# A second tile table: five expert tiles and six shared blocks placed ahead of the last batch's routing

## The chip, the cores and the metric

One core of a Trainium2 chip runs the kernel. The metric is device time in microseconds (us), lower is better. TensorE (PE in the profile) multiplies, VectorE (DVE), ScalarE (ACT) and GpSimd (POOL) do elementwise work, and SyncE (SP) issues most of the DMAs; POOL issues the indirect ones.

## The reference

The input has 4 batches of 256 tokens of 256 features. What is computed, cut to what matters here:

```
h = layernorm(x) * (1 + ca) + sa                       # modulation from c
x = x + ga * attention(h)                              # 16 heads, chunks of 32 keys chosen per token
h = layernorm(x) * (1 + cb) + sb
scores = sigmoid(h @ gate_w.T); top 2 of 8 experts, weights normalised, times 2.5
routed = sum over the two experts of weight * (silu(h @ w1[e]) * (h @ w3[e])) @ w2[e]
shared = (silu(h @ sw1) * (h @ sw3)) @ sw2
x = x + gb * (routed + shared)
```

## The kernel before, in words

Every engine has its own program, written out by hand; semaphores order them. Attention runs batch by batch. Each call of `iteration(b, ...)` (one on each of PE, DVE, ACT and POOL) works on batch b's four key heads and, between them, on the head of the next batch and the tail of the one before: residual (`x2`), layer norm (`x2_norm`, `h2`), gate and top 2 (`gate`), rank of each token among its expert's tokens and its slot (`route`), scatter of the rows (`slot_rows`). The last iteration, b = 3, has no next batch. In it ScalarE also rounds the weights of experts 6 to 8 (`w_high`) and POOL subtracts to get their low halves (`w_low`, L505 to L508, called from L517 to L528 with `range(6, E + 1)`).

An expert's tokens lie one after another in an HBM buffer of 128-row tiles (`h2_slots`). A matrix product of the feed-forward part is three products of high and low halves. One unit, q, is a block of 128 tokens: `hidden(q)` (PE, 6 matmuls of 352 columns), `tanh` (ACT), `gated` (DVE), `turn_g` (PE, 2 transposes), `g_high` (ACT), `g_low` (DVE), `down` (PE, 6 matmuls of 256 columns), `y_take` (ACT). Units 0 to 7 are the shared expert on the 8 token blocks; units 8 to 30 are the 23 tiles of the routed experts (`TILES`, as many as can be needed). A routed tile is loaded by SP (`f_xr`, L381), turned by PE (`turn_x`) and split by ACT and DVE (`x_high`, `x_low`), two units ahead.

Which rows and which expert a tile has is only known when all four batches are routed. DVE's `table` (L1206 to L1221) works it out from the counts (`base_row`), PE turns the result (L1708), `table_row` (L1226) puts it into `t_row`, and SP and PE read its 23 values into registers (L373, L1715). So after the last iteration the shared units 0 to 7 run between the steps of batch 3's tail (L1249 to L1275 on DVE, L1681 to L1711 on PE, L747 to L766 on ACT), and the loop over the 23 tiles starts after the table (L1720).

Outputs of the tiles go to HBM by SP (`store`, 8 tiles behind the loads; `f_yrow` has four buffers). `DONE[b]` is the number of tiles that must be stored before batch b's rows can be gathered: 11, 15, 19 and 23. POOL gathers with four indirect DMAs per batch (L548 to L556). Then DVE weighs and sums (`routed`), PE turns back (`back`), DVE adds the residual (`finish`), SP writes the batch (`result`). For batches 0 and 1 these steps stand inside the tile loop, for 2 and 3 behind it.

Of the kernel before, what the change touches and what calls it, by code (L numbers as in the profile page):

```python
# [12 lines left out]
P = 128  # L13
B = 4
# [23 lines left out]
DONE = [(b + 1) * 2 * NT + E - 1 for b in range(B)]  # L38
YLAG = 8
POOL_CONSTS = 29  # L40
# [6 lines left out]
TAB_STEPS = 17  # L47
ROUTE_CONSTS = 20
# [51 lines left out]
def build(nc, x, xT, wq, wk, wv, wr, wl, wo, gains_d, gains_hd, gains_rd, gateT, cT, wmod, wffn, out):  # L100
    with ExitStack() as top:
# [34 lines left out]
        with ExitStack() as early:  # L136
            w_o, qT = sb("w_o", [P, H, D], F32, early), sb("qT", [P, HKV, NI, G, S], F32, early)
        f_xr = sb("f_xr", [P, 4, D])
        f_xhi, f_xlo = sb("f_xhi", [P, 2, KF, P], F32R), sb("f_xlo", [P, 2, KF, P], F32R)
        f_yrow, f_yg = sb("f_yrow", [P, 4, D]), sb("f_yg", [P, 2, 2, NT, D])  # L140
# [6 lines left out]
        with ExitStack() as early:  # L147
# [9 lines left out]
        sb("gap3", [P, 1220])  # L157
        t_row = sb("t_row", [2, TILES], I32)
# [51 lines left out]
        d_sc = sb("d_sc", [P, 2, COLS])  # L210
# [8 lines left out]
        ld_xr, st_y = [sem(f"ld_xr{i}") for i in range(4)], [sem(f"st_y{i}") for i in range(4)]  # L219
        ld_yg = [sem(f"ld_yg{b}") for b in range(B)]  # L220
# [6 lines left out]
        route_const, tab_steps, tab_prod, hT_prod, h_ready, h0_taken, hsq_ready, base_ready, stat_prod, rows_prod, s_steps = (  # L227
            sem(n) for n in ("route_const", "tab_steps", "tab_prod", "hT_prod", "h_ready", "h0_taken", "hsq_ready", "base_ready", "stat_prod", "rows_prod", "s_steps"))
# [46 lines left out]
        f_whi, f_wlo = tiles("f_whi"), tiles("f_wlo")  # L275
        f_hu, f_gT, f_xT, f_dn, f_back = (tiles(n) for n in ("f_hu", "f_gT", "f_xT", "f_dn", "f_back"))
        f_tanh, f_gh, f_xh, f_y = (tiles(n) for n in ("f_tanh", "f_gh", "f_xh", "f_y"))
        f_gate, f_gl, f_xl = tiles("f_gate", ("a", "g")), tiles("f_gl"), tiles("f_xl")
        f_sum, f_fin = tiles("f_sum", [f"{k}{t}" for k in range(2) for t in range(NT)]), tiles("f_fin")
        f_pad = sem("f_pad")  # L280
# [22 lines left out]
        def tile_of(q):  # L303

            return divmod(q, NT) if q < STAT else None

        def x_bank(q):

            return (R0, 0)[q % 2]

        def g_bank(q):

            return R1 if q < STAT else (R1, 1)[q % 2]
# [8 lines left out]
        def _(sp):  # L322
# [40 lines left out]
            def store(j):  # L363
                sp.wait_ge(*f_y.at(STAT + j, "done"))
                sp.dma_start(ys_tiles[bass.ds(row[j], 1), :, :].rearrange("o p d -> (o p) d"), f_yrow[:, j % 4, :]).then_inc(st_y[j % 4], 16)

            def result(b):
                sp.wait_ge(*f_fin.at(2 * b + 1, "done"))
                sp.dma_start(out.rearrange("(k p) b l -> p k b l", p=P)[:, :, b, :], f_out[:, :, b, :]).then_inc(st_out, 16)

            sp.wait_ge(st_zero_y, 16 * (E + 1))
            sp.wait_ge(tab_steps, TAB_STEPS)
            _, row = nc.values_load_multi_w_load_instructions(  # L373
                t_row[0:1, :], engines=[mybir.EngineType.SP], min_val=0, max_val=SLOTS // P - 1,
                skip_runtime_bounds_check_because="the row of a tile is a prefix sum of counts that add up to at most TILES tiles")
            sp.wait_ge(st_rows, 16 * 2 * NT * B)
            for j in range(TILES + YLAG):
                if j < TILES:
                    if j >= 4:
                        sp.wait_ge(*f_xT.at(j - 4, "done"))  # L380
                    sp.dma_start(f_xr[:, j % 4, :], xs_tiles[bass.ds(row[j], 1), :, :].rearrange("o p d -> (o p) d")).then_inc(ld_xr[j % 4], 16)  # L381
# [6 lines left out]
            sp.wait_ge(st_out, 16 * B)  # L388
# [10 lines left out]
        def _(pool):  # L399
# [148 lines left out]
            for b in range(B):  # L548
                for i in range(4):
                    pool.wait_ge(st_y[i], 16 * len(range(i, DONE[b], 4)))  # L550
                if b >= 2:
                    pool.wait_ge(*f_sum.at(b - 2, f"1{NT - 1}"))
# [1215 lines left out]
```

## Time and profile before

| | us |
|---|---|
| device time, median of 3 runs | 418.31 (416.59 to 420.84) |
| device time of the profiled execution | 418.28 |
| span of the profiled execution, first to last instruction | 416.6 |
| PE busy, share of the span | 362.5 (87%) |
| DVE busy | 256.4 (62%) |
| ACT busy | 181.5 (44%) |
| POOL busy | 108.8 (26%) |

All times of instructions below are in us from the start of the span. The span leaves out 1.7 us of the device time of the same execution. An x behind a number counts instructions; the bracket at the end of a row is the idle time of the engine ahead of it and who ended it.

### The profile page before, as it was taken

The numbers are of one execution on the slowest core, as the hardware profiler recorded it, in microseconds if no ns is written. First come the engines' busy times: TensorE is split into PE (matmuls) and PEld (weight loads), VectorE is DVE, ScalarE is ACT, GpSimd is POOL, SyncE is SP. The second block draws the span as 40 slices with busy tenths as digits, with TensorE's granted clock in tenths as the row PEclk, the third lists the DMA queues.
The fourth block names the chain that finished last, engine by engine and source line by source line (L and its number), as shares of the span: only waits on it lengthen the run. The fifth ranks groups of instructions, "written<-read, shape, count | busy, mean of one in ns | idle before, by whom it ended". The sixth has DMA issues, their size and how long they took to land.

```text
span 416.6 us, 6743 instructions
## 1 busy us (share of the span) xinstructions
PE 362.5 (87%) x2131; PEld 305.4 (73%) x2131; DVE 256.4 (62%) x830; ACT 181.5 (44%) x441; POOL 108.8 (26%) x157
## 2 busy tenths in 40 slices
PE   7986989999999999999999999877867859999831
PEld 7675876788788678787688787766756748999820
DVE  4579156766168799265698364799166435666742
ACT  2442323876524655434654534743312314655410
POOL 6001101418162113142113132155401210003461
PEclk9999688999999999999999999997996757999985
DMA  7990001999997000010000003200100022445442
GB/s 208 411 359 10 0 2 40 350 384 356 340 345 242 1 2 0 2 38 15 0 1 2 0 27 115 91 0 1 52 0 1 18 85 78 126 128 163 132 138 76
DMA packets 35490, 45.18 MB, mean 108 GB/s; under 512 B 3328, under 2 KB 31744, under 8 KB 35200
## 3 DMA queue, kind: packets, MB, share of 16 engines
q1 hardware_dynamic: 33920, 40.56, 28.7%
q0 software_dynamic: 1536, 4.20, 3.3%
q8 instruction: 18, 0.29, 0.3%
q14 instruction: 16, 0.13, 0.1%
HBM read 19.71 MB, written 25.03 MB: 107 GB/s over the span
## 4 chain that ended last, share of the span: by engine, by line
PE 58%; DVE 19%; issue 7%; ACT 6%; DMA 5%; POOL 2%; SPq 1%; POOLq 0%; DVEq 0%; ACTq 0%
PE banks L1301 52%; PE banks L1446 3%; DMA f_yg<-y_slots,idx 3%; DMA w_q<-wq 2%; PE banks L1647 2%; POOL f_yg L555 1%; DVE smax L997 1%; ACT ao L638 1%; DVE nw L796 1%; DVE nw L797 1%; ACT d_sc L625 1%; PE banks L1656 1%; DVE tail L1051 1%; ACT qT L606 1%; DVE wpair L1012 1%
## 5 line engine op out<-in xcount | busy, mean ns | idle before, releaser
L1301 PE MATMUL banks<-hcur,w_q 128*128 128x224 f32 x256 | 55.6, 368 | 5.1 <-ACT qT L606 3.3
L1301 PEld LDWEIGHTS banks<-hcur,w_q 128*128 128x128 f32 x256 | 47.8, 194 | 10.9 <-ACT qT L606 6.6
L1301 PE MATMUL banks<-ao,w_o 128*128 128x224 f32 x256 | 51.7, 355 | 0.6 <-ACT ao L638 0.6
L395 POOL TENSOR_TENSOR d_sc<-d_sc,wpair 128x512 f32<-128x512 f32 x16 | 22.6, 1415 | 108.1 <-DVE wpair L1012 108.1
L1301 PEld LDWEIGHTS banks<-ao,w_o 128*128 128x128 f32 x256 | 48.0, 192 | 2.7 <-issue 1.4
L625 ACT ACTIVATE d_sc<-d_sc,rnq 128x224 f32<-128x224 f32 (+6 forms) x112 | 34.5, 395 | 28.7 <-DVE rnq L798 18.2
L631 ACT ACTIVATE pt<-banks 128x512 f32<-128x512 f32 (+1 forms) x48 | 21.9, 527 | 38.3 <-PE banks L1446 38.3
L1301 PE MATMUL banks<-pt,v_sb 128*128 128x384 f32 (+1 forms) x96 | 37.1, 522 | 0.9 <-ACT pt L631 0.9
L1301 PE MATMUL banks<-w_kv,hcur 128*128 128x512 f32 (+1 forms) x96 | 34.9, 504 | 0.4 <-ACT hcur L572 0.4
L605 ACT ACTIVATE q_sq<-banks 128x448 f32<-128x448 f32 x32 | 17.4, 543 | 40.8 <-PE banks L1301 40.7
L1301 PEld LDWEIGHTS banks<-kT,qT 128*128 128x128 f32 x224 | 32.4, 196 | 2.6 <-DVE qeps L891 1.4
L1301 PE MATMUL banks<-kT,qT 128*128 128x224 f32 (+6 forms) x224 | 32.7, 299 | 1.6 <-DVE qeps L891 1.3
L555 POOL DMA_INDIRECT f_yg<-y_slots,idx x16 | 16.3, 1020 | 56.0 <-issue 47.0
L1301 PE MATMUL banks<-w_ffn,f_ghi 128*128 (+1 forms) x124 | 29.3, 330 | 1.2 <-ACT f_yrow L745 0.7
L1301 PEld LDWEIGHTS banks<-pt,v_sb 128*128 128x128 f32 x96 | 17.9, 190 | 14.5 <-issue 10.2
L1446 PE MATMUL banks<-ident,d_sc 128*128 128x128 f32 (+3 forms) x160 | 21.8, 285 | 6.1 <-POOL d_sc L395 6.0
L1301 PEld LDWEIGHTS banks<-w_kv,hcur 128*128 128x128 f32 x96 | 15.8, 196 | 12.5 <-issue 10.9
L1008 DVE TENSOR_REDUCE ssum<-d_sc 128x16 f32<-128x512 f32 (+1 forms) x32 | 18.9, 612 | 9.6 <-ACT d_sc L625 9.6
L507 POOL TENSOR_TENSOR w_ffn<-w_raw,w_ffn 128x1216 fp32r<-128x1216 f32 x9 | 24.7, 2759 | 0.0
L1446 PEld LDWEIGHTS banks<-ident,d_sc 128*128 128x128 f32 (+3 forms) x160 | 18.6, 138 | 7.9 <-POOL d_sc L395 6.5
L1301 PE MATMUL banks<-w_ffn,f_xhi 128*128 x92 | 23.6, 339 | 0.7 <-DVE f_xlo L1194 0.7
L1647 PE MATMUL banks<-ident,f_g 128*128 128x128 f32 x62 | 13.0, 294 | 12.1 <-DVE f_glo L1189 12.1
(235 smaller groups left out, 694.4 us busy)
## 6 DMA issues: line engine op xcount, KB each, us to landing
h_slots<-zrow SPq DMA_DIRECT2D x9, 1024.0 KB, 10.5
y_slots<-zrow SPq DMA_DIRECT2D x9, 1024.0 KB, 11.0
w_raw<-wffn SPq DMA_DIRECT2D x9, 608.0 KB, 6.4
f_xr<-h_slots SPq DMA_DIRECT2D x23, 128.0 KB, 2.1
y_slots<-f_yrow SPq DMA_DIRECT2D x23, 128.0 KB, 1.8
w_q<-wq SPq DMA_DIRECT2D x2, 1024.0 KB, 10.2
w_o<-wo SPq DMA_DIRECT2D x1, 2048.0 KB, 19.8
wmod_sb<-wmod SPq DMA_DIRECT2D x1, 1024.0 KB, 13.5
```

The lines of the kernel that those rows point to most:

```text
L395: return eng.tensor_tensor(seg, seg, w, ALU.mult)
L507: pool.tensor_tensor(w_ffn[:, e, 1, :], w_raw[:, e, 1, :], w_ffn[:, e, 0, :].bitcast(F32), ALU.subtract)\
L555: pool.indirect_dma_start(f_yg[:, b % 2, k, t, :], None, ys[:, :], bass.IndirectOffsetOnAxis(idx[:, b, k, t:t + 1], 0), bounds_check=SLOTS ...
L605: act.activation(q_sq[:, u % 2, :, 2 * m:2 * m + 2, :], src, ACT.Square).then_inc(*a_q.does(f"sq{name}"))
L606: act.activation(qT[:, u, :, 2 * m:2 * m + 2, :], src, ACT.Copy).then_inc(*a_q.does(f"q{name}"))
L625: act.activation(seg, seg, ACT.Exp, scale=rnq[:, u % HKV, i - 1:i]).then_inc(*a_exp.does(f"e{i}"))
L631: act.activation(pt[:, c0:c0 + 2 * count - 1:2, :], ps[:, bk, 0:count * P].rearrange("p (c r) -> p c r", r=P), ACT.Copy).then_inc(*a_pt.do ...
L638: act.activation(ao[:, u % 2, i0:i1, :, :].rearrange("p i h q -> p (i h q)"), ps[:, bk, 0:(i1 - i0) * P], ACT.Copy).then_inc(*a_ao.does(st ...
L1008: step(v_w, b * HKV, u, name, dve.tensor_reduce(ssum[:, u % 2, p0:p1], seg, AX, ALU.add), wait=name == "sumB")
L1301: ins = pe.matmul(out_, w, m, start=start and n == 0, stop=stop and n == len(pairs) - 1, skip_group_check=True)
L1446: ins = pe.transpose(ps[0:rows, bk, m * P:(m + 1) * P], d_sc[:, u % 2, c0:c0 + rows], ident[:, :])
L1647: ins = pe.transpose(ps[:, g_bank(q), k * P:(k + 1) * P], f_g[:, q % 2, k * P:(k + 1) * P], ident[:, :])
```

## The change

Three of the four batches already fill at least five whole tiles, whatever the draw. A second, smaller table (`early_table`) is made from the counts of batches 0 to 2 during the last iteration, and names five whole tiles. The order of the 31 units becomes: six shared blocks of batches 0 to 2, the five early tiles, the two shared blocks of batch 3, the 18 tiles left. `hidden(0)`, `tanh(0)`, `hidden(1)` and `turn_g(0)` stand inside the last iteration, and units 2 to 10 between the steps of batch 3's tail. The low halves of the weights 6 to 8 go from POOL to DVE; POOL scatters batch 3's rows ahead of copying its residual. On DVE the steps of the tail stand first and the steps of the units are put between their parts; the norm and the gate are cut into parts for that. `DONE` becomes 16, 19, 19, 23; `f_yrow` gets eight buffers, `f_yg` three batches' worth; sums, back turns, finishing and the last result go by half batches; only batch 0's sum and back turn stand in the loop's last units. POOL sets five more constants at the start.

```diff
+EARLY = 5
+MAIN = TILES - EARLY
-DONE = [(b + 1) * 2 * NT + E - 1 for b in range(B)]
+DONE = [2 * NT + E - 1 + EARLY, TILES - 2 * NT, TILES - 2 * NT, TILES]
+HEAD = (B - 1) * NT
+SEQ = [("shared", i) for i in range(HEAD)] + [("routed", r) for r in range(EARLY)] \
+    + [("shared", i) for i in range(HEAD, STAT)] + [("routed", r) for r in range(EARLY, TILES)]
...
+        def sum_after(b):
+            return at_routed[DONE[b] - 1] + 7
```

On SP:

```diff
+            sp.wait_ge(early_steps, EARLY_STEPS)
+            _, early_rows = nc.values_load_multi_w_load_instructions(
+                e_row[0:1, :], engines=[mybir.EngineType.SP], min_val=0, max_val=SLOTS // P - 1,
...
+            sp.wait_ge(st_rows, 16 * 2 * NT * (B - 1))
+            sp.wait_ge(*pe_pt.at((B - 1) * HKV, "2", 2))
+            for j in range(EARLY):
+                load(j)
             sp.wait_ge(tab_steps, TAB_STEPS)
...
-            for j in range(TILES + YLAG):
+            for j in range(EARLY, TILES + YLAG):
...
                 if j - YLAG == DONE[0] + 5:
                     result(0)
-            for b in range(1, B):
-                result(b)
+            result(1)
+            result(2)
+            for t in range(NT):
+                result(B - 1, t, t + 1)
```

On POOL:

```diff
-            iteration(B - 1, False, True, range(6, E + 1))
+            iteration(B - 1, False, True)
+            slot_rows(B - 1, 0)
+            pool.wait_ge(tab_steps, TAB_STEPS)
             keep_x2(B - 1, 0)
-            keep_lo(B - 1, 0)
-            slot_rows(B - 1, 0)
...
-                if b >= 2:
-                    pool.wait_ge(*f_sum.at(b - 2, f"1{NT - 1}"))
+                if b == B - 1:
+                    for t in range(NT):
+                        pool.wait_ge(*f_sum.at(0, f"1{t}"))
```

On DVE:

```diff
+            def early_table():
+                z = 4
+                count = base_row[:, B - 1, :]
+                early(dve.tensor_tensor(e_ge[:, :, :], e_limit[:, :, :], count.unsqueeze(2).broadcast_to([P, E, E]), ALU.is_le))
+                early(dve.tensor_reduce(e_scan[:, 0, z:], e_ge[:, :, :], AX, ALU.add))
...
+            def w_low(e):
+                dve.wait_ge(*f_whi.at(e, "done"))
+                dve.tensor_tensor(w_ffn[:, e, 1, :], w_raw[:, e, 1, :], w_ffn[:, e, 0, :].bitcast(F32), ALU.subtract)\
+                   .then_inc(*f_wlo_v.does("done"))
...
+            early_table()
+            w_low(6)
+            gated(0)
+            w_low(7)
+            early_row()
+            g_low(0)
+            gated(1)
+            w_low(8)
+            x2(B - 1, 0)
+            g_low(1)
+            x2_norm(B - 1, 0, lambda: gated(2))
+            gated(3)
+            h2(B - 1, 0)
+            g_low(2)
+            h2_high(B - 1, 0)
+            gated(4)
+            gate(B - 1, 0, second_half=False)
+            g_low(3)
+            gate(B - 1, 0, first_half=False)
+            take_x(5)
+            gated(5)
+            shares(B - 1, 0)
+            route(B - 1, 0)
+            g_low(4)
+            take_x(6)
+            gated(6)
+            table_first()
+            g_low(5)
+            take_x(7)
+            gated(7)
+            table_second()
+            g_low(6)
+            table_row()
+            low_last()
+            for q in range(8, NSEQ + 1):
```

On PE, inside the last iteration:

```diff
+                if last_:
+                    hidden(0)
                 transposes(b, 3)
                 project(b, 2)
                 values(b, 3)
+                if last_:
+                    hidden(1)
+                    turn_g(0)
+                    pe.wait_ge(*a_gate.at(b, "rows", -1))
+                    pe.wait_ge(early_steps, EARLY_STEPS - 1)
+                    pe.transpose(ps[0:2, 1, 0:P], e_at[:, :], ident[:, :]).then_inc(early_prod, 1)
```

On PE, behind it:

```diff
+            down(0)
+            turn_g(1)
+            pe.wait_ge(early_steps, EARLY_STEPS)
             tail_x(B - 1, 0)
-            hidden(1)
...
             hidden(2)
+            hidden(3)
+            _, early_experts = nc.values_load_multi_w_load_instructions(
...
+            down(1)
+            turn_g(2)
             tail_h(B - 1, 0)
+            hidden(4)
+            turn_g(3)
             tail_gate(B - 1, 0)
             tail_rows(B - 1, 0)
+            down(2)
+            hidden(5)
+            turn_g(4)
+            take_x(5)
+            down(3)
             tail_rank(B - 1, 0)
...
+            hidden(6)
+            turn_g(5)
+            take_x(6)
+            down(4)
+            hidden(7)
+            turn_g(6)
+            take_x(7)
+            down(5)
+            hidden(8)
+            turn_g(7)
             pe.wait_ge(tab_steps, TAB_STEPS - 1)
             pe.transpose(bank("rk")[0:2, 0:P], t_at[:, :], ident[:, :]).then_inc(tab_prod, 1)
+            take_x(8)
             down(6)
+            for q in range(9, NSEQ + 2):
+                if q == HEAD + EARLY:
...
+                    _, main_experts = nc.values_load_multi_w_load_instructions(
```

## Rows read from the trace of the kernel before

**Rows 1.** Windows by stage: length, busy time of each engine (instructions), granted clock.

```profile
core 0: us, PE busy (x) PEld busy (x) DVE busy (x) ACT busy (x) POOL busy (x), PEclk, DMA share, GB/s
303.00:345.70 42.70, 28.35 (x143) 25.16 (x141) 21.89 (x93) 10.12 (x28) 5.81 (x6) 0.71 0.08 25
303.96:337.61 33.65, 22.72 (x118) 20.60 (x117) 18.96 (x86) 8.20 (x23) 5.81 (x6) 0.76 0.05 17
345.70:384.00 38.30, 38.30 (x277) 37.86 (x278) 23.64 (x72) 21.64 (x69) 4.10 (x4) 0.96 0.43 131
400.00:416.60 16.60, 2.23 (x8) 1.43 (x8) 5.10 (x12) 0.00 (x0) 4.54 (x5) 0.59 0.34 101
```

**Rows 2.** Windows of about one unit each, between batch 3's steps and in the loop.

```profile
322.30:326.10 3.80, 3.80 (x17) 3.73 (x17) 0.86 (x3) 0.83 (x3) 0.00 (x0) 0.50 0.02 4
351.20:353.32 2.12, 2.12 (x19) 2.10 (x18) 1.35 (x5) 1.27 (x5) 0.00 (x0) 1.00 0.37 112
```

**Rows 3.** Timeline, weighing a head's probabilities undisturbed (254) and beside POOL's low halves.

```profile
254.40 0.19 DVE L1012 TENSOR_TENSOR wpair<-srec,rw 128x28 f32<-128x28 f32 x1
254.62 0.56 DVE L395 TENSOR_TENSOR d_sc<-d_sc,wpair 128x384 f32<-128x384 f32 x1
254.67 1.41 POOL L395 TENSOR_TENSOR d_sc<-d_sc,wpair 128x512 f32<-128x512 f32 x1 [3.25 <-DVE wpair L1012]
...
277.01 5.46 POOL L507 TENSOR_TENSOR w_ffn<-w_raw,w_ffn 128x1216 fp32r<-128x1216 f32 x2
277.14 2.67 DVE L1012 TENSOR_TENSOR wpair<-srec,rw 128x28 f32<-128x28 f32 x1
...
279.85 3.04 DVE L395 TENSOR_TENSOR d_sc<-d_sc,wpair 128x384 f32<-128x384 f32 x1
...
283.85 2.40 PE L1446 MATMUL banks<-ident,d_sc 128*128 128x128 f32 x10 [5.46 <-POOL d_sc L395]
```

**Rows 4.** Timeline, batch 3: last projection, residual, slots, table, first loads, first tile.

```profile
299.82 3.29 PE L1301 MATMUL banks<-ao,w_o 128*128 128x224 f32 x16 [0.58 <-ACT ao L638]
...
303.15 0.81 DVE L1025 SCALAR_TENSOR_TENSOR x2cur<-banks,mod_out,x2T 128x224 f32<-128x224 f32 x2 [9.18 <-PE banks L1301]
...
329.33 0.17 DVE L1099 CAST idx_cur<-gdst 128x4 int32<-128x4 f32 x1
...
337.44 0.17 DVE L1226 CAST t_row<-banks 2x23 int32<-2x23 f32 x1 [2.34 <-PE banks L1708]
...
339.92 11.85 SPq L381 DMA_DIRECT2D f_xr<-h_slots  x9
...
345.68 0.95 PE L1301 MATMUL banks<-w_ffn,f_xhi 128*128 x2 [0.70 <-DVE f_xlo L1194]
```

**Rows 5.** Timeline, DVE: a low half of a unit, five steps of the table.

```profile
315.27 0.42 DVE L1189 TENSOR_TENSOR f_glo<-banks,f_ghi 128x256 fp32r<-128x256 f32 x1
...
331.63 1.15 DVE L1214 TENSOR_TENSOR t_scan<-t_scan 128x32 f32<-128x32 f32 x5
```

**Rows 6.** Timeline, one of POOL's scatters and a DVE instruction that starts beside it.

```profile
250.45 0.98 POOL L497 DMA_INDIRECT h_slots<-hrow,idx_cur  x1 [0.30 <-issue]
...
250.82 0.19 DVE L797 TENSOR_TENSOR nw<-nw,qvar 128x28 f32<-128x28 f32 x1
```

**Rows 7.** Timeline, the end: last tile's output, batch 3's gathers, sums, back turn, finish.

```profile
399.40 0.38 ACT L745 ACTIVATE f_yrow<-banks 128x256 f32<-128x256 f32 x1 [1.26 <-PE banks L1301]
...
402.53 1.00 POOL L555 DMA_INDIRECT f_yg<-y_slots,idx  x1 [2.04 <-issue]
...
406.50 1.01 POOL L555 DMA_INDIRECT f_yg<-y_slots,idx  x1 [0.30 <-issue]
410.18 0.88 DVE L1235 SCALAR_TENSOR_TENSOR f_comb<-f_yg,cwt,f_ysh 128x256 f32<-128x256 f32 x2 [3.69 <-DMA f_yg<-y_slots,idx]
...
411.91 1.12 PE L1677 MATMUL banks<-ident,f_comb 128*128 128x128 f32 x4 [6.34 <-DVE f_comb L1239]
413.06 0.88 DVE L1245 SCALAR_TENSOR_TENSOR f_out<-banks,modT,x2T 128x256 f32<-128x256 f32 x2 [1.21 <-PE banks L1677]
```

More of the change, by code:

```diff
@@ L363, in store @@
             def store(j):
[L364 to L369, printed above, removed]
-            sp.wait_ge(st_zero_y, 16 * (E + 1))
+                sp.wait_ge(*f_y.at(at_routed[j], "done"))
@@ new lines, in _ @@
+            sp.wait_ge(st_zero_y, 16 * (E + 1))
+            sp.wait_ge(early_steps, EARLY_STEPS)
+            _, early_rows = nc.values_load_multi_w_load_instructions(
+                e_row[0:1, :], engines=[mybir.EngineType.SP], min_val=0, max_val=SLOTS // P - 1,
+                skip_runtime_bounds_check_because="three batches fill at least EARLY tiles, and the row of one is a prefix sum over the experts")
+            row = list(early_rows)
+            sp.wait_ge(st_rows, 16 * 2 * NT * (B - 1))
@@ new lines, in _ @@
+            gate(B - 1, 0, second_half=False)
[17 more added lines that the diff above has]
+            for q in range(8, NSEQ + 1):
+                if q < NSEQ:
+                    gated(q)
+                g_low(q - 1)
+                take_x(q)
+                for b in range(3):
+                    for t in range(NT):
+                        if q == sum_after(b):
+                            routed(b, t)
+                        if q == sum_after(b) + 2:
+                            finish(b, t)
@@ L1234, in routed @@
+            for b in range(B):
                 for t in range(NT):
[L1235 to L1236 removed]
+                    if sum_after(b) > NSEQ:
+                        routed(b, t)
                 for t in range(NT):
[L1238 removed]
@@ L1288, in _ @@
-            for b in range(2, B):
-                routed(b)
-                finish(b)
+                    if sum_after(b) + 2 > NSEQ:
+                        finish(b, t)
         @block.tensor
@@ L1684, in _, with take_x @@
+                ins.then_inc(*f_back.does(str(t)))
+            def take_x(q):
+                if x_at(q) is not None:
+                    turn_x(x_at(q))
+            down(0)
+            turn_g(1)
+            pe.wait_ge(early_steps, EARLY_STEPS)
             tail_x(B - 1, 0)
-            hidden(1)
-            pe.wait_ge(f_pad, 1)
-            turn_g(0)
             hidden(2)
-            turn_g(1)
-            down(0)
+            hidden(3)
+            _, early_experts = nc.values_load_multi_w_load_instructions(
+                e_row[1:2, :], engines=[mybir.EngineType.PE], min_val=0, max_val=E,
+                skip_runtime_bounds_check_because="one more than a sum of at most E - 1 mask entries, as EARLY tiles are full")
@@ L1710, in _ @@
             down(6)
-            down(7)
-            pe.wait_ge(*a_gate.at(B - 1, "rows"))
-            pe.wait_ge(*f_wlo.at(E, "done"))
-            pe.wait_ge(tab_steps, TAB_STEPS)
-            _, expert = nc.values_load_multi_w_load_instructions(
-                t_row[1:2, :], engines=[mybir.EngineType.PE], min_val=0, max_val=E,
-                skip_runtime_bounds_check_because="an expert's place is a sum of mask entries that is at most E")
-            turn_x(STAT)
-            turn_x(STAT + 1)
```

439 lines of the change are left out of this document (241 added, 198 removed).

## The prediction, made before the changed kernel ran

> **What bounds the kernel now.** I read the windows by stage first, then the timeline of each stage, then the last instructions. In the tile loop (345.7 to 384) PE is busy all 38.30 us [rows 1]: TensorE sets the pace there, and one unit takes 2.12 [rows 2]. Ahead of it, from 303 to 345.7, no engine is the limit: PE is busy 28.35 of 42.70 at a mean clock of 0.71, DVE 21.89 [rows 1]. That stage is a chain through batch 3: residual (303.96), slots (329.50), table (337.61), first loads (339.92), first tile (345.68) [rows 4]. Behind 400 no engine is busy for a third of the time [rows 1]; there a chain of gathers ends the kernel [rows 7]. And in the last iteration PE stands 5.46 us because POOL's low halves hold up the weighing [rows 3]. The reader is to see three waits that other work could fill, and one loop that is full.
>
> **Part 1: the low halves leave POOL.** At 277.01 POOL starts two of them, at 277.14 DVE starts `wpair`, and `wpair` takes 2.67 where 254.40 shows 0.19; the weighing behind it takes 3.04 for 0.56, each as long as POOL's piece lasts. PE gets the result at 283.85 [rows 3]. Without POOL's pieces `wpair` starts at the same 277.14, POOL's weighing 0.27 later and for 1.41 as at 254.67, so PE starts at about 278.9: minus 4.95. Ten transposes behind the stall take 2.40, at half clock by the look of it; some 1.5 come back there and in the next projection (an estimate from half of the ten's 2.40 and a bit of the next 3.2). Against that PE gets two hidden products (0.95 each, like the six matmuls in a unit's 2.12), one turn and one small transpose, 2.5 together. They fill about 1.0 of waits, among them the one ahead of the last projection (0.58) [rows 4]. Sum: minus 4.95, minus 1.5, plus 1.5: the residual is done at 299.0 instead of 303.96. Bounds: minus 6.5 (all fill waits) and minus 2.5 (none does and no clock comes back).
>
> The cover for DVE: its new work ahead of the residual is the early table (16 steps at 1.15 / 5 = 0.23 to 0.26 each, about 3.9 [rows 5]), three low halves and two `gated` (0.35 a step, beside 0.42 for 256 columns [rows 5]: 1.4) and small things, 0.6. A low half on DVE is in no row: 384 columns of the same kind take 0.56 [rows 3] and 256 take 0.42 [rows 5], so 1.1 ns a column: 1216 columns give 1.45; the ends are 0.56 and POOL's own 2.73. With 1.45 the sum is 10.3, in a gap from about 287.3 (batch 2 routed) to 298.1 (last projection ends). It just fits. With 2.73 each the residual is 3.4 later. Next to them POOL scatters batch 2's rows. A DVE instruction with two SBUF inputs that starts beside such a scatter (0.98) takes its usual 0.19 [rows 6], so I charge nothing. The Trainium skill, page "SBUF — State Buffer", section "Who interferes with whom", speaks against that: a DVE instruction with two SBUF inputs and a GpSimd instruction that reads SBUF exclude each other, and whichever is first keeps the shared interface to its end. If a scatter counts as such a reader, each low half could stand aside for one scatter; the sum by it is under the rivals.
>
> **Part 2: the chain from the residual to the table.** Before: 303.96 to 337.61, 33.65, with DVE busy 18.96 in 86 instructions [rows 1]. Most of the rest is DVE waiting while PE, in its written order, first waits for unit steps that DVE does late. After: the same steps, three `x_low` more (0.42 each [rows 5]), one step of the table (0.2), one `gated` less (0.7): 19.7 busy. Each of some 87 instructions has about 0.035 of gap (0.23 of pitch in the table's five for 0.19 of work): 22.8 if DVE never waits. I add 1.7 for the turns of the residual and of the norm (two of four transposes each, on the path): 24.5, so the table stands at 323.5. Bounds: 22.8, and 33.65 plus 1.3 if the waits all stay. I take the lower side because in the new order PE has the unit steps ready that DVE asks for: to the rank PE has 12 us of work at full clock in a stretch of 14. Slots come at about 314.6 instead of 329.50; the scatter ends before the table does, so its landing is covered.
>
> Early loads: batch 2's rows are scattered from 288 on, the five loads can go out at about 298 (2.31 from a table to the first load on SP before [rows 4]), and the first is turned at about 311: 10 us of cover. If that went, `turn_x` stands in PE's queue ahead of `down(3)` and batch 3's rank, and everything would wait.
>
> **Part 3: the loop.** From the table to the first tile it was 8.07 [rows 4]. After it: the last low half (0.7), three rounds of `gated`, `g_low`, `x_low` (1.5 each) that end the early tiles with one hidden product (0.95) each between them, and PE's reading of 18 registers (0.9; bounds 0 and SP's 2.31): about 8. I add 1 for half clock: from 303 to 345.7 the mean was 0.71, and one unit at 0.50 took 3.80 for 2.12 [rows 2]. So unit 11 starts at S = 332.5 with 20 units to go, where before 23 started at 345.68. Bounds of S: 329 (22.8, no clock lost) and 338.
>
> **Part 4: the end.** Batches 1 and 2 now both wait for tile 18, unit 26, whose output is taken in the 18th iteration: S + 18 x 2.12 + 0.38 = S + 38.6. From an output to the first gather it was 2.75 (399.78 to 402.53). POOL's four gathers of batch 3 start 1.32 apart ((406.50 - 402.53) / 3) [rows 7]. Batches 1 and 2 are eight gathers, 10.5 in one run on POOL; the last tile is out 7.8 after tile 18 (two units, half ones, batch 0's back turn and about 1.2 of wait for batch 0's sum), so batch 3's gathers find POOL still busy: POOL, not TensorE, ends the kernel. Waits for more semaphores at each batch: 0.8. Last gather starts at S + 38.6 + 2.75 + 10.5 + 0.8 + 3.97 = S + 56.6. It lands 3.68 later (406.50 to 410.18); the half sum is 1.0 (two of 0.48), the half back turn 0.7 (half of 1.12 and its start), the half finish 0.6 (four quarters before: 0.88), output to the end 2.6 (413.94 to 416.6) [rows 7]. End: S + 65.2 = 397.7; with the 1.7 outside the span 399.4. The halves save about 1.2 against 0.88, 0.88, 1.12, 0.88 in whole. The bounds for gathers on end: 1.0 apart (their own duration) and 1.7: minus 3.5 to plus 4.2. SP holds the last tile's store behind batch 0's result; the store is then about 0.7 late and has 2 of slack.
>
> **At no cost:** five more constants on POOL at the start (small ones like the table's 0.2 steps [rows 5], about 1 us together, before anything that could need them); moved buffers; batch 3's residual copy, now behind the table. If DVE's first use of the constants were late, it would cost 1 at most.
>
> The sum against the profiled execution (418.28; the median is 418.31): 399.4, minus 18.9.
>
> **Rivals.**
>
> *The chain keeps half clock.* PE idles while it waits for DVE's norm and table, as it does now (clock 0.71 [rows 1]). The Trainium skill, page "TensorE: Matmul & The Clock Gate", section "What's actually happening", says that the throttled clock is the default and activity releases it. For it: unit steps at 3.80. Against: idle gaps become shorter, at most some 2. Half of the 8 units' 1.7 extra on the path: S = 338, time 405.
>
> *Gathers in one long run are slower.* Twelve follow each other where four did. At 1.7 apart: 399.4 + 4 = 403.5. Against: four in a row show no growth.
>
> *DVE's low halves stand aside for the scatters.* Three times one scatter (0.98) on the path ahead of the residual: 399.4 + 3 = 402.4. The 0.19 beside it speaks against [rows 6]. This is what the rule of part 1 would do here.
>
> *The change does not do what it says.* The first early tile arrives late, and PE waits ahead of the rank. At 15 late the chain is as long as before and the loop starts as late: about 415. Against: 10 us of cover.
>
> *Slower than before: the clock does not come back in the loop.* A unit then costs 3.80 to 4.2 in place of 2.12, about 2 more. At nine units or more at half clock the gain of 18.9 is gone; with all 18 up to tile 18 it is 399.4 + 36 = 435. The place is the loop's start, which now follows a stretch of small mixed pieces. Against: the loop before has 0.96 in its first 38 us, behind a stage of 0.71 [rows 1].
>
> **Numbers.** Forecast 0.62, half clock 0.19, gathers 0.07, standing aside 0.04, not doing it 0.05, slower 0.03. The predicted time is 399.4. The range takes S from 329 (396 less 1.5 for quicker gathers: 394.5) to the half clock's 405 and a late residual of 3 on top: 408. A measurement tells about 1% from no change here (three runs spread over 1.0%). Faster by over 1%: the first four cases, 0.92; within 1%: 0.05; slower: 0.03.
>
> **What would show it.** Right: no POOL piece at 277 and PE's wait there under 1; residual at 299; `t_row` near 323; unit 11 near 332 and 2.12 from then on; eight gathers 1.3 apart behind tile 18 and four more at once; last gather near 389. Wrong: units of 3.8 between 300 and 335; DVE waiting for `f_xhi` or PE for `f_xr` ahead of the rank; gathers further apart; or `x2cur` waiting for DVE rather than for PE.

## The result, and the profile of the changed kernel

| | before | after |
|---|---|---|
| device time, median | 419.03 us (4 runs, 416.59 to 420.84) | 397.51 us (4 runs, 395.21 to 398.59) |
| span of the profiled execution | 416.6 | 393.4 |
| mean granted clock | 0.927 | 0.962 |

The ratio is 0.948, 95% interval 0.942 to 0.955: 21.5 us less. A second series, on another chip, gave 0.956 (0.952 to 0.960), medians 399.70 and 418.32. The time of 399.4 that was predicted lies between the two series, and both lie in the range.

Five lengths, read from the timeline, hold the whole span, and the experiments are told in them. *Start*: up to the first block of queries. *Early*: from there to batch 2's residual. *R*: from batch 2's residual to batch 3's (starts of `x2cur`). *Chain*: from there to `t_row` (starts). *Loop start*: from there to the first unit of the steady loop (before: first tile, 23 units to go; after: unit 11, 20 to go). *Rest*: from there to the end.

| | start | early | R | chain | loop start | rest |
|---|---|---|---|---|---|---|
| before | 57.4 | 202.4 | 43.35 | 34.29 | 8.24 | 70.9 |
| after | 55.2 | 202.4 | 37.64 | 23.87 | 8.72 | 65.6 |
| difference | -2.2 | 0 | -5.7 | -10.4 | +0.5 | -5.3 |

In two of the runs below, lows_alone and lows_back, the profiled execution was a slow one that lost 6 to 8 us in *early* at a lower granted clock, so of their profiles only the stages behind it are compared; the ratios leave slow executions out, the medians do not.

First the timeline around the weighing that had waited (its rows of before: [rows 3]); columns are start, duration, engine, line, operation, and in the bracket the wait ahead of it:

```profile
274.91 0.19 DVE L1068 TENSOR_TENSOR wpair<-srec,rw 128x28 f32<-128x28 f32 x1
275.13 0.56 DVE L441 TENSOR_TENSOR d_sc<-d_sc,wpair 128x384 f32<-128x384 f32 x1
...
276.65 1.31 PE L1588 MATMUL banks<-ident,d_sc 128*128 128x128 f32 x10 [0.49 <-POOL d_sc L441]
```

`wpair` is back to 0.19 from 2.67, and PE's wait of 5.46 is 0.49; the ten transposes, at full clock now, take 1.31 for 2.40 (from 280.3 to 287.1 the clock before was at half, 0.50).

Next the chain and the start of the loop (its rows of before: [rows 4]):

```profile
295.21 0.81 DVE L1081 SCALAR_TENSOR_TENSOR x2cur<-banks,mod_out,x2T 128x224 f32<-128x224 f32 x2
...
302.17 1.09 PE L1624 MATMUL banks<-ident,tail 128*128 128x128 f32 x4 [2.49 <-DVE tail L1102]
...
311.90 0.17 DVE L1170 CAST idx_cur<-gdst 128x4 int32<-128x4 f32 x1
...
319.08 0.17 DVE L1309 CAST t_row<-banks 2x18 int32<-2x18 f32 x1
...
321.50 0.58 PE L1443 MATMUL banks<-w_ffn,f_xhi 128*128 x2 [1.30 <-DVE f_xlo L1271]
...
324.74 0.59 PE L1443 MATMUL banks<-w_ffn,f_xhi 128*128 x2 [0.86 <-DVE f_xlo L1271]
...
327.80 0.56 PE L1443 MATMUL banks<-w_ffn,f_x_hi 128*128 128x352 f32 x2 [0.89 <-DVE f_g L1258]
```

The reader is to see three things. The residual (295.21) has no wait of DVE ahead of it, where there were 9.18 before: DVE was through with its new work just in time. PE has one wait of 2.49 in the chain, for DVE's norm. And from each of the last two early tiles (321.50, 324.74) to the next unit it takes 3.2 and 3.1, waits of PE included, where a unit of the loop takes 2.12 [rows 2].

The windows of the same stages (columns as in [rows 1]):

```profile
296.02:319.25 23.23, 18.10 (x119) 16.66 (x118) 19.38 (x87) 8.20 (x25) 3.89 (x4) 0.93 0.12 39
302.20:305.20 3.00, 3.00 (x12) 2.93 (x13) 2.15 (x6) 0.15 (x1) 0.00 (x0) 0.50 0.00 0
327.80:366.00 38.20, 38.20 (x289) 37.84 (x290) 23.41 (x71) 22.34 (x71) 2.51 (x3) 1.00 0.35 112
370.00:393.40 23.40, 6.95 (x30) 3.79 (x30) 12.64 (x35) 1.48 (x4) 12.00 (x12) 0.65 0.44 129
```

In the chain DVE is busy 19.38 of 23.23, where it was 18.96 of 33.65: the work stayed, the waiting went. Behind PE's wait the granted clock is at half for some three microseconds, 1.2 of 2.4 GHz.

Last the gathers on POOL (batch 0's last; the first of batch 1; the first and the last of batch 3) and, between them, the last tile's output on ScalarE (the rows of before are [rows 7]):

```profile
366.88 1.00 POOL L607 DMA_INDIRECT f_yg<-y_slots,idx  x1 [0.30 <-issue]
371.23 1.00 POOL L607 DMA_INDIRECT f_yg<-y_slots,idx  x1 [3.36 <-issue]
...
373.73 0.38 ACT L798 ACTIVATE f_yrow<-banks 128x256 f32<-128x256 f32 x1 [1.75 <-PE banks L1443]
...
381.65 1.03 POOL L607 DMA_INDIRECT f_yg<-y_slots,idx  x1 [0.30 <-issue]
...
385.59 1.00 POOL L607 DMA_INDIRECT f_yg<-y_slots,idx  x1 [0.30 <-issue]
```

Twelve gathers run from 371.23 to 386.59 with 0.30 between them: batch 3's wait for nothing but POOL. From the last tile's output to the end it is 19.7 (373.73 to 393.4), for 17.2 before (399.40 to 416.6): the end has become longer. So *rest* is 7.8 shorter up to that output, 6.4 of it the three units fewer at 2.12 each, and 2.5 longer behind it.

### The profile page after: what moved, and what is told of

Same layout as the page of the kernel before. It is cut to its first block, busy times and chain, and to the rows that moved or that the text cites. A ratio compares the mean times of both kernels' runs of the same rounds, so it can differ in the third digit from the quotient of the medians.

```text
span 393.4 us, 6800 instructions
## 1 busy us (share of the span) xinstructions
PE 352.9 (90%) x2132; PEld 296.5 (75%) x2132; DVE 259.2 (66%) x860; ACT 180.5 (46%) x441; POOL 102.2 (26%) x158
## 4 chain that ended last, share of the span: by engine, by line
PE 68%; DVE 14%; issue 7%; ACT 6%; POOL 2%; DMA 2%; POOLq 0%; DVEq 0%; ACTq 0%
PE banks L1443 59%; PE banks L1588 4%; PE banks L1496 2%; DMA f_yg<-y_slots,idx 2%; PE banks L1679 1%; POOL f_yg L607 1%; PE banks L1813 1%; ACT d_sc L677 1%; ACT qT L658 1%; DVE nw L852 1%; DVE nw L853 1%; DVE smax L1053 1%; ACT ao L690 1%; DVE bn6o L1090 1%; DVE tail L1109 1%
## 5 line engine op out<-in xcount | busy, mean ns | idle before, releaser
L1443 PE MATMUL banks<-w_ffn,f_ghi 128*128 (+1 forms) x124 | 26.1, 303 | 2.4 <-DVE f_glo L1262 2.4
L548 POOL DMA_INDIRECT h_slots<-hrow,idx_cur x16 | 17.4, 1090 | 30.8 <-DVE idx L1171 27.2
L1443 PE MATMUL banks<-w_ffn,f_xhi 128*128 x92 | 22.6, 327 | 2.2 <-DVE f_xlo L1271 2.2
L1253 DVE SCALAR_TENSOR_TENSOR f_a<-f_th,banks 128x176 f32<-128x176 f32 x31 | 10.4, 336 | 20.2 <-ACT f_th L711 20.2
L711 ACT ACTIVATE f_th<-banks 128x176 f32<-128x176 f32 x31 | 9.8, 317 | 27.7 <-PE banks L1443 27.7
L1053 DVE TENSOR_REDUCE smax<-banks 128x16 f32<-128x512 f32 (+1 forms) x32 | 19.7, 615 | 4.0 <-PE banks L1443 3.7
```

What stands on the lines that cost most here:

```text
L548: pool.indirect_dma_start(xs[:, :], bass.IndirectOffsetOnAxis(idx_cur[:, k, t:t + 1], 0), hrow[:, t, :], None, bounds_check=SLOTS - 1, oob ...
L711: act.activation(f_th[:, q % 2, :], ps[:, SA + q % 2, 0:HE], ACT.Tanh, scale=0.5).then_inc(*f_tanh.does("done"))
L1053: step(v_sc, b * HKV, u, f"max{name}", dve.tensor_reduce(smax[:, u % 2, p0:p1], src, AX, ALU.max))
L1253: dve.scalar_tensor_tensor(out=f_a[:, q % 2, :], in0=f_th[:, q % 2, :], scalar=1.0, in1=h_, op0=ALU.add, op1=ALU.mult)\
L1443: ins = pe.matmul(out_, w, m, start=start and n == 0, stop=stop and n == len(pairs) - 1, skip_group_check=True)
```

## The experiments

Stage lengths of all runs, in one table; the expectations stand below. Times of one kernel spread over 1 to 2%, and in the profiled executions *start*, which no edit below touches, varies by 3.8 us; so the stage lengths decide, and the times back them. A median is set beside those of its own series alone: experiments 1, 2, 7 and 8 are one (kernel before: 417.70), 4, 5 and 9 the second (418.32), 3, 6 and 10 the third (419.34).

| | start | early | R | chain | loop start | rest | median |
|---|---|---|---|---|---|---|---|
| lows_alone | 57.2 | 210.5 | 37.20 | 35.37 | 8.16 | 69.2 | 414.75 |
| pe_order | 58.0 | 202.4 | 43.37 | 25.89 | 8.15 | 71.3 | 411.04 |
| lows_and_order | 55.3 | 202.4 | 37.20 | 29.03 | 8.15 | 72.4 | 407.47 |
| after_again | 58.1 | 201.8 | 37.67 | 25.53 | 8.66 | 65.3 | 399.70 |
| lows_back | 55.1 | 208.8 | 44.20 | 24.03 | 8.70 | 66.7 | 405.10 |
| after_warm | 58.4 | 202.4 | 37.65 | 22.64 | 8.83 | 65.4 | 396.05 |
| no_gathers0 | 55.3 | 202.4 | 37.67 | 23.80 | 8.69 | 65.6 | 399.31 |
| no_gathers2 | 55.2 | 201.7 | 37.66 | 25.52 | 8.68 | 62.9 | 394.98 |
| early3 | 58.9 | 201.7 | 37.67 | 25.56 | 6.79 | 62.7 | 394.21 |
| early3_done19 | 57.0 | 202.4 | 37.67 | 23.92 | 6.81 | 63.6 | 394.05 |
| early3_warm | 56.3 | 202.4 | 37.65 | 22.65 | 6.80 | 63.5 | 390.95 |
| early3_warm_late0 | 56.9 | 202.4 | 37.65 | 22.64 | 6.85 | 61.7 | 391.81 |

**1. The low halves alone, in the kernel before.**

```diff
-            iteration(B - 1, False, True, range(6, E + 1))
+            iteration(B - 1, False, True)
+            for e in range(6, E + 1):
+                w_low(e)
             keep_x2(B - 1, 0)
```

> The kernel before, with only the three low halves on POOL moved: from between the weighings to behind the last scatter of batch 2, ahead of the copy of batch 3's residual. My theory (POOL's low halves hold up the weighing, and that wait is on the path): PE's wait of 5.46 at the weighing goes below 1, the residual is about 5 earlier, and nothing behind it takes that back: about 413.3 for 418.3. Rival (the wait was filled by something else that is late anyway, so that the residual does not move): 418, no change. In between would mean that PE gets only part of the lost clock back: 415 to 416.

Ratio 0.991 (0.985 to 0.997), some 3.9 us less. The residual came 6.15 earlier (43.35 to 37.20), so the wait was on the path. The chain got 1.1 longer: in this run too a small step of the norm takes 2.54 (308.06), for the reason that the third run shows.

**2. The order alone, in the kernel before** (on PE; ScalarE's gate steps move with it):

```diff
             hidden(2)
+            tail_h(B - 1, 0)
             turn_g(1)
             down(0)
-            tail_h(B - 1, 0)
+            tail_gate(B - 1, 0)
+            tail_rows(B - 1, 0)
             hidden(3)
             turn_g(2)
             down(1)
-            tail_gate(B - 1, 0)
-            tail_rows(B - 1, 0)
-            for q in (4, 5):
...
+            hidden(4)
             tail_rank(B - 1, 0)
```

> The kernel before, with the order on PE and ScalarE alone changed: batch 3's norm turn, gate and rank stand ahead of unit pieces that wait for DVE (no early tiles, no second table, no steps split on DVE). My theory (the chain from the residual to the table was long because PE, in its written order, waited for unit steps ahead of the chain's): the turn of the norm is about 2.5 earlier, the gate 3 more, the rank 2 more, so the table stands 6 to 8 earlier and the kernel takes about 411. Rival (what shortened the chain is the work that was put ahead, two units before the residual, and without it the same unit pieces are late elsewhere): the table moves by less than 2, 417 to 418. Second rival (PE waits longer in front of the chain's steps, its clock falls to half and the units take 3.8): slower than 418.

The table came 8.4 earlier (34.29 to 25.89), the median is 411.04 for 417.70 beside it, the ratio 0.988 (0.983 to 0.993). That is 3 to 7 us, less than the 8.4 of the stage; between the two profiled executions (416.6 and 409.1) it is 7.5, as the stages give. Why the other executions show less is open. The window from the residual's end to the table:

```profile
304.57:329.82 25.25, 19.57 (x118) 18.15 (x117) 18.80 (x85) 8.02 (x23) 5.83 (x6) 0.84 0.06 22
```

DVE's 18.80 stand for 18.96 before [rows 1]; the same work fits into 25.25 instead of 33.65, with no early tile and no second table. My theory of the chain holds, and "the units put ahead" falls as its main cause. Here the clock was at half for 6.9 of the chain (311.7 to 318.6).

**3. Both at once.**

> The kernel before with both small edits at once: the low halves on POOL behind the scatters, and the order on PE and ScalarE with the chain first. No early tiles, no second table, no half batches. It splits the gain. If the two add up (5.7 to 6.2 at the residual, 8.1 to 8.4 in the chain), the kernel takes about 404 for 418, and the early tiles with all that goes with them are worth only the rest, some 5 of 20. Rival (they share one gain, because the clock or a wait of the other kind takes over): 409 to 411.

Ratio 0.976 (0.969 to 0.983), median 407.47: between the two expectations. R kept its whole 6.15, but the chain was 29.03, not 25.89. The timeline of POOL and DVE in it, and below it the same step of the norm in pe_order:

```profile
292.26 8.23 POOL L507 TENSOR_TENSOR w_ffn<-w_raw,w_ffn 128x1216 fp32r<-128x1216 f32 x3 [1.62 <-DMA h_slots<-hrow,idx_cur]
...
296.79 0.75 DVE L1036 BATCH_NORM_STATS2 bn6o<-banks 128x6 f32<-128x256 f32 x2
...
297.98 2.53 DVE L1041 TENSOR_SCALAR varo<-mvo 128x2 f32<-128x2 f32 x1
300.55 0.52 DVE L795 TENSOR_SCALAR nw<-varo 128x2 int32<-128x2 int32 x1
```

```profile
306.84 0.17 DVE L1039 TENSOR_SCALAR varo<-mvo 128x2 f32<-128x2 f32 x1
```

POOL's low halves had only moved: now the third of them (a third of 8.23, so from 297.75 on) lies beside the norm, and a step on 2 columns that takes 0.17 takes 2.53, up to its end. From the start of the residual to the end of the norm it is 2.75 longer than in pe_order, most of the 3.1. DVE steps that read PSUM (`banks`), as the 0.75 for two statistics, go through at their usual price. So the low halves had to leave POOL and not merely the weighing; on DVE, at 1.42 each in a gap, they and the rest of the work put ahead of the residual cost the path no more than 0.45 (R of 37.64 for 37.20). The Trainium skill, page "SBUF — State Buffer", section "Who interferes with whom", names this: a fast-mode `tensor_scalar` and a GpSimd instruction lock each other out of a shared pair of ports, while a DVE instruction with at most one SBUF input outside these modes is free. The 2.53 and the 0.75 agree with that; that the step of 2.53 was in a fast mode is not shown by any run.

**4. The low halves back on POOL, in the changed kernel** (`iteration(B - 1, False, True, range(6, E + 1))` on POOL, the three `w_low` gone from DVE).

> The changed kernel with the low halves of experts 6 to 8 back on POOL between the weighings and gone from DVE. My theory (the same wait comes back and is on the path): PE waits about 5 at the weighing again, the residual is 4 to 6 later and the kernel takes about 402 for 397.5; the scatters of batch 2, with no low half of DVE beside them, take about 1.0 each instead of 1.80 and 1.64. Rival (DVE, freed of three times 1.42, or the two hidden products inside the iteration make up for it): within 1 of 397.5.

```profile
287.95 2.39 PE L1585 MATMUL banks<-ident,d_sc 128*128 128x128 f32 x10 [5.47 <-POOL d_sc L441]
```

The wait is back, 5.47 for 5.46, R is 44.20, 6.5 more, and the median 405.10 beside 399.70, with ratios to the kernel before of 0.967 (0.961 to 0.973) and 0.956 (0.952 to 0.960). The rival falls. The 16 scatters of this run take 996 ns on average, for 1090 in the changed kernel; see the last section.

**5. The changed kernel again.**

> The changed kernel, unchanged, as the ground for the three beside it: 397.5, within the spread of its runs (395.2 to 398.6). If the 2.2 us that it is ahead of the kernel before already at the first block of queries come from how the start's loads land from run to run, its first block of queries moves by 1 to 2 here as well; if they come from the change, it stands at 55.2 again.

Its first block of queries stands at 58.1, not 55.2; over all runs of this family it lies between 55.1 and 58.9. The 2.2 us at the start are chance, and no part of the change. And the chain is not always 23.87: 25.53 here, and near one of these two values in the five other runs that leave this stage as it is. Its window and the half-clock stretch in it:

```profile
298.31:323.19 24.88, 19.68 (x119) 18.27 (x118) 19.40 (x87) 8.31 (x25) 3.89 (x4) 0.86 0.11 37
305.60:312.40 6.80, 6.80 (x31) 6.66 (x31) 4.45 (x20) 1.98 (x6) 0.00 (x0) 0.50 0.01 2
```

After the same wait of 2.5 the clock stays low for 6.8 us instead of 3.4, and gate and rank run in it. In all seven executions the two go together: 3.4 to 3.5 us at half clock with a chain of 23.8 to 24.0 (four of them), 6.8 with 25.5 to 25.6 (three).

**6. That wait filled**, in the changed kernel:

```diff
             turn_g(2)
+            idle(16)
             tail_h(B - 1, 0)
```

> The changed kernel with 16 transposes of the identity on PE (about 1.8 at full clock) in front of the turn of batch 3's norm, where PE waits 2.5 for DVE; their result is not used. Theory (that wait is what lets the granted clock fall to half, in some runs for 3 us and in others for 8, and the chain is 23.9 or 25.5 long by it): the clock stays at 1.00 from 302 to 310, and from the start of the residual to the table it is 22.5 to 23.3 in place of 23.9 or 25.5; the kernel is 1 to 2 faster, 396 to 398 beside 397.5 to 399.7. Rival (DVE alone sets the chain, PE's clock is hidden): 23.9, no change. Second rival (the transposes are in the way of the turn): later by up to 1.

```profile
299.24:321.24 22.00, 18.65 (x135) 17.05 (x134) 19.30 (x86) 8.12 (x25) 3.89 (x4) 1.00 0.13 41
...
302.73 1.91 PE L1496 MATMUL banks<-ident 128*128 128x128 f32 x16
305.39 0.63 PE L1624 MATMUL banks<-ident,tail 128*128 128x128 f32 x4 [0.75 <-DVE tail L1102]
```

The clock is 1.00 through the chain, and the chain 22.64: 1.2 less than in one execution of the changed kernel and 2.9 less than in the other. The ratio is 0.944 (0.937 to 0.952), which alone would not tell it from the changed kernel. The rival of the prediction that the chain keeps half clock was thus true in part.

**7. Batch 0's gathers left out** (POOL clears their buffer behind the table).

> The changed kernel without the four gathers of batch 0: POOL clears that buffer behind the table instead, so batch 0's routed part is left out of the output. Theory A (the 4.7 between the issue of tile 18's store and the first gather of batch 1 is that store's landing, slowed by the gathers of batch 0 that the same DMA engines still move): the gap falls to about 2.75, the run of 12 gathers starts 1.9 earlier and the kernel ends 1.9 earlier, about 395.6 where the changed kernel has 397.5. Theory B (the gap is POOL working through eight waits on semaphores): the gap stays at 4.7 and the time within 0.5.

Half a miss. The view of DMAs for tile 18's store (window 366 to 367; the last number of its line is the time from issue to landing, a queue's line has packets, MB and share) in the changed kernel, in this run and in early3_done19 below:

```profile
y_slots<-f_yrow SPq DMA_DIRECT2D x1, 128.0 KB, 3.7
```

```profile
q8 instruction: 1, 0.02, 7.3%
...
y_slots<-f_yrow SPq DMA_DIRECT2D x1, 128.0 KB, 2.5
```

```profile
y_slots<-f_yrow SPq DMA_DIRECT2D x1, 128.0 KB, 1.7
```

The first gather followed the issue by 4.65 (366.58 to 371.23), 3.81 (366.63 to 370.44) and 2.62 (366.53 to 369.15): the landing and 0.9 to 1.3 more; in after_again, after_warm, lows_back and no_gathers2 it is 0.9 too, with landings of 2.4 to 4.9. So the gap is the store's landing, and POOL's eight waits (theory B) are not it. But without the four gathers the landing was still 2.5, and beside them it was 2.4 in after_warm, so that the gathers as its cause are not shown. What the view has in that stretch of no_gathers0 is one packet of another kind (*instruction*, 0.02 MB); that it held the store up is not shown either. And the end did not move, 65.6 from the start of the loop as before (the ratio, 0.960 with 0.937 to 0.983, says no more): the run of gathers began 42.58 behind the start of the loop, no earlier than the changed kernel's own executions allow (43.43, 42.85, and 42.07 in after_warm), one gather was slower (1.22 at 381.00), and the last one's rows were in use 3.70 after its start, for 3.14.

**8. Batch 2's gathers left out.**

> The changed kernel without the four gathers of batch 2: its sums read the rows gathered for batch 1, so batch 2's routed part in the output is another's. My theory (POOL's run of gathers ends the kernel): POOL is through with batch 1 at 376.4 instead of 380.35, and batch 3's gathers wait only for the last tile's store (issued at 374.42, so 377.2 to 378.4): the end is 2 to 3 earlier, 394.5 to 395.5 for 397.5. Rival (the last tile, the sums and the back turns end it, POOL's queue is hidden): within 0.5.

```profile
375.74 1.00 POOL L607 DMA_INDIRECT f_yg<-y_slots,idx  x1 [0.30 <-issue]
379.85 1.09 POOL L607 DMA_INDIRECT f_yg<-y_slots,idx  x1 [3.11 <-DVE f_comb L1364]
```

Now POOL waits ahead of batch 3's first gather, at 51.04 behind the start of the loop, for the last tile's store (issued 375.45, landed 3.3 later); the sum that the bracket names was done long before it. The rest is 62.9 for 65.6. The time does not show it: the ratio to the kernel before is 0.951 (0.939 to 0.963), where the changed kernel had 0.948 and 0.956. By the stages, POOL's run ended the changed kernel, as forecast; behind it, 2.7 us earlier, stands the last tile.

**9. Three early tiles.** `EARLY = 3`, and

```diff
-DONE = [2 * NT + E - 1 + EARLY, TILES - 2 * NT, TILES - 2 * NT, TILES]
+DONE = [2 * NT + E - 1 + EARLY, 4 * NT + E - 1 + EARLY, TILES - 2 * NT, TILES]
```

(and batch 0's result stays behind the store of tile 21). In early3_done19 the second line is left as it was.

> The changed kernel with three early tiles instead of five (so 14, 18, 19 and 23 stored tiles free the four batches' gathers for 16, 19, 19 and 23); the order of the 31 units is the same but for the two shared blocks of batch 3, which come two units earlier. Theory A (two of the five early tiles cover nothing, since the two shared blocks cover the loads behind the table as well; and POOL's gathers end the kernel): the loop starts where it did, within 1; batch 0's gathers come two units earlier, batch 1's wait for tile 17, and the run of 12 starts 3 to 4 earlier; the last tile's store then decides: about 2.5 less, 395 for 397.5. Theory B (each early tile covers a unit of the time from the table to the loop): two units more behind the table, 2 x 2.12 = 4.2 more, 401.7.

> As the one with three early tiles, but batch 1's gathers still wait for 19 tiles. It tells the two parts of that kernel apart: the batch 0 gathers that are out of the way of tile 18's store (theory A: about 1.9 of the 2.5) and the one tile fewer that batch 1 waits for (the rest). Theory A: 395.6; theory B of that run: 401.7.

Medians 394.21 and 394.05 for 399.70 beside them; ratios to the kernel before 0.941 (0.936 to 0.946) and 0.942 (0.938 to 0.946) for 0.956. Theory B falls, and theory A was too small. The timeline of PE in early3, units 9 to 11, where `t_row` starts at 323.89:

```profile
326.03 0.56 PE L1443 MATMUL banks<-w_ffn,f_x_hi 128*128 128x352 f32 x2 [1.05 <-DVE f_g L1258]
...
328.56 0.48 PE L1443 MATMUL banks<-w_ffn,f_x_hi 128*128 128x352 f32 x2
...
330.68 0.48 PE L1443 MATMUL banks<-w_ffn,f_xhi 128*128 x2
```

Unit 11 starts 6.79 behind the table, for 8.72. About half of these 1.9 us is that with shared blocks in these places there is no `f_xlo` to wait for (units 9 and 10 start 0.3 and 1.0 earlier). The other half, 0.9, is PE's wait ahead of unit 11 in the changed kernel, 0.89 at 327.80. Its bracket names `f_g`, but that was done at 327.07:

```profile
326.73 0.34 DVE L1258 TENSOR_TENSOR f_g<-f_a,banks 128x176 f32<-128x176 f32 x1
```

What stands there in the code is PE's reading of the 18 registers; with three early tiles it stands ahead of unit 9, in a wait that was there anyway. That the reading fills the wait is inferred, no run takes it away. Nearly 2 us more are at the end: batch 0's gathers are out of the way and the run of twelve starts 41.3 behind the start of the loop in early3_done19, for 42.9 in after_again and 43.4 in the first execution. Waiting for one tile less brings it to 39.3 in early3, but there batch 3's gathers then wait:

```profile
379.10 0.99 POOL L607 DMA_INDIRECT f_yg<-y_slots,idx  x1 [0.30 <-issue]
381.65 1.00 POOL L607 DMA_INDIRECT f_yg<-y_slots,idx  x1 [1.56 <-DVE f_comb L1366]
```

The bracket names batch 0's sum, which was done at 371.4 (370.88 and 0.48); what they wait for is the store of the last tile, issued at 377.62 and landed 2.9 later.

**10. The two gains together, and batch 0 out of the last units** (in the second: batch 0's sum behind the last unit, and its result behind the last store).

```diff
-            return at_routed[DONE[b] - 1] + 7
+            return at_routed[DONE[b] - 1] + (7 if b else 20)
```

> Three early tiles, with the same 16 transposes. If the two edits add up: 1 to 2 under the kernel with three early tiles (394.2), so 392 to 393.5; the loop starts 6.6 behind the table as in that kernel and the table comes 22.5 to 23.3 behind the start of the residual. Rival: as that kernel, 394.

> As the one before, and batch 0's sum, back turn and finish stand behind the last unit, not inside the last ones, and its result goes out behind the last tile's store. Theory (with three early tiles POOL's run of gathers no longer ends the kernel: batch 3's gathers waited 1.56 for the last tile's store, and batch 0's steps among the last units hold that tile up): the last tile's output comes about 1 earlier than 46.5 behind the start of the loop, POOL's run has no hole, and the end is about 1 earlier, 391 to 392.5. Rival (the sums that now pile up behind the last unit are late for the next ones): no change or up to 2 slower.

early3_warm: 390.95, ratio 0.934 (0.929 to 0.940). The gains add: chain 22.65, loop start 6.80. It is the fastest of all by its median, 28 us under the kernel before, though its interval overlaps those of the two kernels with three early tiles (0.936 to 0.946), so that in the time the second gain is not shown apart. early3_warm_late0 did step by step what was expected (last tile's output 45.4 behind the start of the loop for 46.4, no hole in POOL's run, rest 61.7 for 63.5), but its median of 391.81 (0.937, 0.931 to 0.943) can't be told from that of early3_warm. The gain of 1.8 in the profile is not shown in the time.

## Why the prediction was right, step by step

The time was right, and so were the causes named; the sum was helped by errors that cancel.

*The low halves.* Forecast 5.0 less up to the residual, measured 5.7, and 6.15 alone: the wait gave 4.97 (5.46 to 0.49; forecast 4.95), which leaves 1.2 for the clock where "1.5 come back" was forecast, and the work put ahead cost 0.45, less than the 1.5 charged. A low half on DVE took 1.42 (1.45 from the price per column). The early table took 2.8 (285.14 to 287.94) for the 3.9 forecast: its steps are small ones of 0.20 apart. Nothing came of that: DVE reached the residual without a wait, so the gap was just filled, and "It just fits" was right with nothing to spare.

*The chain.* Forecast 24.5 from the residual's end, measured 23.23 and 24.88. The reason given, that DVE waits while PE first waits for unit steps, is shown by pe_order: order alone makes 8.4 of the 10.4, and beside the execution with as long a stretch of half clock (25.53) 8.4 of 8.8. DVE's busy time was forecast at 19.7 and is 19.4. The lower bound of 22.8 was too high: at full clock it is 22.00.

*The loop's start.* Forecast 9.0 from the end of `t_row`, measured 8.55 (319.25 to 327.80), with a unit of 2.12 in the loop as forecast. Here too errors cancel. The 1 added for half clock has nothing to stand for: the granted clock is 1.00 from 319.1 on. Against that, the rounds were priced at 1.5 and a product of 0.95, 2.45, and the two early tiles took 3.2 and 3.1. No row gives the 0.9 for reading the registers; PE's wait in that place is 0.89, 0.73 of it after `f_g` was done. What I had not seen is that the fourth and fifth early tile make this stretch longer: with three the stretch is 1.9 us shorter.

*The end.* Forecast 65.2 from unit 11 on, measured 65.6. Here two errors cancel. "From an output to the first gather it was 2.75" was carried over from a place where nothing else moved; here it is 4.65, and 3.3 to 5.8 in other executions of this end. Against that, the 0.8 for waiting on more semaphores does not exist (1.30 from batch to batch, as within one), and the last gather landed in 3.14 for 3.68. That POOL ends the kernel is shown by the stages of no_gathers2.

*The rivals.* Longer runs of gathers are no slower: 1.305 apart over twelve. The low halves do not stand aside for the scatters. The early loads were in time: PE shows no wait for `f_xr`. The clock came back in the loop (1.00). Half clock in the chain came true for a part, 1.2 to 2.9 us of it.

*What is no gain of the change.* 2.2 of the 23.2 us between the two profiled executions are the start, which varies by 3.8 from run to run. Without them the profiled time would be some 397.4 for the 399.4 forecast.

*What the parts are worth.* lows_and_order, two small edits, gains 10 to 12 us (407.47, ratio 0.976) of the 19 to 22. The second table, the early tiles, the low halves on DVE and the rearranged end bring the other 8 to 10 together, and the fourth and fifth early tile have no share in it. No run has these parts one by one. By the stages, the low halves on DVE give the 2.75 of the norm, and the three units fewer behind the table 6.4; the rearranged end shows no gain, since behind the last tile it is longer than before.

## What to carry to other kernels

An engine with a written order waits for the first thing in it, so look for the chain that sets the end and put its steps first on every engine before adding work to fill the waits; here that alone made 8.4 of the 10.4 us that the chain became shorter. Work put ahead to cover a wait should stop where other work covers it already: two tiles fewer took some 4 us less. A heavy elementwise step that is moved away on POOL must not land beside another DVE step that it holds up (2.53 for 0.17 here), and a short wait of PE can be worth filling for the clock alone.

## What the runs showed of the hardware that was not expected

*A long DVE instruction with two inputs in SBUF, begun first, holds up POOL's scatter, and a scatter begun first does not hold up DVE.* The scatters of batch 2 in the changed kernel, and the low halves of DVE beside them:

```profile
287.05 0.97 POOL L548 DMA_INDIRECT h_slots<-hrow,idx_cur  x1 [0.30 <-issue]
288.33 1.80 POOL L548 DMA_INDIRECT h_slots<-hrow,idx_cur  x1 [0.30 <-issue]
290.43 1.64 POOL L548 DMA_INDIRECT h_slots<-hrow,idx_cur  x1 [0.30 <-issue]
...
287.86 1.42 DVE L1349 TENSOR_TENSOR w_ffn<-w_raw,w_ffn 128x1216 fp32r<-128x1216 f32 x1
289.81 1.42 DVE L1349 TENSOR_TENSOR w_ffn<-w_raw,w_ffn 128x1216 fp32r<-128x1216 f32 x1
```

The low half ends at 289.28, and the scatter that began at 288.33 lasts 0.85 longer than that; the next one lasts 0.84 longer than the low half that ends at 291.23. Each looks like a scatter that got nothing done until DVE was through. In lows_back, without these low halves, the mean is back from 1090 ns to 996. In all eight other runs with the low halves on DVE the two scatters take the same 1.78 to 1.81 and 1.64 to 1.67. In [rows 6], where the scatter was first, DVE lost nothing; nor did the low half at 287.86, which began while the scatter of 287.05 was still going and took its usual 1.42. The Trainium skill, page "SBUF — State Buffer", section "Who interferes with whom", says that a `tensor_tensor` was not seen to stall the making of such a DMA's descriptors; these rows differ from that, and the measurement decides.

*One wait of 2.5 us on PE was followed by 3.4 us of half clock in some executions and 6.8 in others* of the same kernel: 301.9 to 305.4 in one, 305.6 to 312.4 in the other. With 0.75 in place of 2.5 there was none.

*A store of 128 KB landed in 1.7 us alone and in 2.4 to 4.9 beside four gathers* (tile 18's store, in one execution and in five), and POOL's next gathers came later by as much. How much of it is the gathers' doing is open: without them it was 2.5 once.
